# Attention exponentials over three PSUM banks instead of two in a fused attention and mixture-of-experts layer

### What does this kernel compute?

```python
qkv = jnp.einsum('bnc,cd->bnd', x, w_qkv)
...
attn = jnp.einsum('bhnd,bhmd->bhnm', q, k)
attn = jax.nn.softmax(attn, axis=-1)
out = jnp.einsum('bhnm,bhmd->bhnd', attn, v)
...
x = _layernorm(x + _L0_attn_ref(x, w_qkv, w_proj, b_proj), axis=-1)
...
s = jax.nn.sigmoid((xf @ router_w.T).astype(jnp.float32))
_, topk_idx = jax.lax.top_k(sel_scores, TOP_K)
...
x = _layernorm(x + _L0_ffn_ref(x, ...), axis=-1)
```

### What was edited?

The units of all steps, heads and batches are numbered in one running sequence and taken three at a time, across the borders of steps, windows and batches. `score_triple` computes three units with three matmuls on three strips, into banks 0 to 2 or 3 to 5 in turn, and one ACTIVATE takes 1,536 columns over the three banks. Two triples are in flight: triple k waits for the exponential of triple k-2. There are 683 triples, the last of two units. `p_sb` becomes a ring of 15 units. Turns and front pieces move: they stand only in a step whose number is divisible by three, which has two triples due, between those two, and a front piece is no longer split. So turns stand in step 1, 2 or 3 of a window and front pieces in step 4, 5 or 6.

```diff
-PAIRS_IN_FLIGHT = 3
-EXP_SLOTS = 4
+TRIPLE = 3
+P_RING = 5 * TRIPLE
...
-            p_sb = sb("p_sb", [P, EXP_SLOTS, GROUP, NC], ctx=ctx)
+            p_sb = sb("p_sb", [P, P_RING, NC], ctx=ctx)
...
-                            wait(sp, scores, count(it, PAIRS, (u + 1) * PAIRS // 2 - PAIRS))
+                            wait(sp, scores, triples_for(GROUP * (it * STEPS + (u + 1) * STEPS // 2 - STEPS)))
...
+                def score_triple(k):
+
+                    wait(pe, exps, k - 1)
+                    for i in units_of(k):
+                        s, j = divmod(i, GROUP)
+                        it, s = divmod(s, STEPS)
+                        (u, c), t = divmod(s // NT, CH), s % NT
+                        if j == 0 and c == 0 and t == 0:
+                            pe.wait_ge(q_in[u], 16 * (it + 1))
+                            pe.wait_ge(k_in[u], K_LOADS * (it + 1))
                         rows = slice(ROWS * j, ROWS * (j + 1))
-                        mm = pe.matmul(psum[:, 2 * slot(p) + hh], k_sb[rows, u, t * P:(t + 1) * P].bitcast(F32R),
+                        mm = pe.matmul(psum[:, i % (2 * TRIPLE)], k_sb[rows, u, t * P:(t + 1) * P].bitcast(F32R),
...
-                    pe.wait_ge(exps, count(it, PAIRS, 2 * s + 2))
+                    first_unit = GROUP * (it * STEPS + s)
+                    pe.wait_ge(exps, triples_for(first_unit + GROUP))
...
+                def triples_before(step):
+
+                    return min(triples_for(GROUP * (step + 1)) + 2, TRIPLES)
...
+                    for w in range(2 * OCH):
+                        turn_off = next(off for off in (1, 2, 3) if ((b * 2 * OCH + w) * NT + off) % TRIPLE == 0)
+                        for off in range(NT):
...
+                            for k in due[:-1]:
+                                score_triple(k)
+
+                            if off == turn_off and step > NT:
+                                turn(it, s // NT - 1)
+                            if off == turn_off + TRIPLE and not first:
+                                front(b, w)
+                            for k in due[-1:]:
+                                score_triple(k)
...
                             weigh(it, s)
...
+                    act.wait_ge(scores, k + 1)
+
+                    wait(act, pv, (units[-1] - P_RING) // GROUP + 1)
+                    at, bank = units[0] % P_RING, units[0] % (2 * TRIPLE)
+                    act.activation(p_sb[:, at:at + len(units), :], psum[:, bank:bank + len(units), :],
+                                   ACT.Exp).then_inc(exps, 1)
```

More of the change, by code:

```diff
@@ L676, in seq_postln_moe_kernel @@
             block = ctx.enter_context(nc.Block())
-            PAIRS = 2 * STEPS
+            UNITS = ITS * STEPS * GROUP
+            TRIPLES = -(-UNITS // TRIPLE)
             OCH = 2 * CH
@@ L681, in seq_postln_moe_kernel, with units_of, triples_for @@
             x_flat = x_t[:].rearrange("p a t c -> p (a t c)")
[L683 to L690, removed]
+            def units_of(k):
+                return range(TRIPLE * k, min(TRIPLE * (k + 1), UNITS))
+            def triples_for(units):
+                return -(-units // TRIPLE)
             def front_of(b, w):
@@ L807, in weigh @@
                         wait(pe, o_norm, count(it, OCH, o - 1))
-                    pe.wait_ge(exps, count(it, PAIRS, 2 * s + 2))
+                    first_unit = GROUP * (it * STEPS + s)
+                    pe.wait_ge(exps, triples_for(first_unit + GROUP))
                     for j in range(GROUP):
                         mm = pe.matmul(psum[32 * j:32 * j + 32, 6 + o % 2], v_w[:, u, t, j, :],
-                                       p_sb[:, s % EXP_SLOTS, j, :], start=(t == 0), stop=(t == NT - 1))
+                                       p_sb[:, (first_unit + j) % P_RING, :], start=(t == 0), stop=(t == NT - 1))
                     mm.then_inc(pv, 1)
@@ L825, in bank_taken, with front @@
                     pe.wait_ge((a_out, u_ready, x1T_out, sig_out)[stage], n + 1)
-                def front(b, w, off):
+                def front(b, w):
                     n, c, stage, bank = front_of(b, w)
-                    if off == 3:
-                        pe.wait_ge(o_norm, count(b, 2 * OCH, w))
-                    if stage == 0 and off == 4:
+                    pe.wait_ge(o_norm, count(b, 2 * OCH, w))
+                    if stage == 0:
                         turn_attn(pe, n, bank)
[L834 to L838, removed]
+                    if stage == 1:
+                        pe.wait_ge(weights_in, 16 * WEIGHTS)
+                        project(pe, n, bank, range(CT))
+                    if stage == 2:
@@ L839, in front @@
                         turn_x1(pe, n, bank)
[L840 to L844, removed]
+                    if stage == 3:
+                        router(pe, n, bank, range(CT))
+                def triples_before(step):
+                    return min(triples_for(GROUP * (step + 1)) + 2, TRIPLES)
                 def body(b, first, last):
[L847 to L853, removed]
+                    for w in range(2 * OCH):
+                        turn_off = next(off for off in (1, 2, 3) if ((b * 2 * OCH + w) * NT + off) % TRIPLE == 0)
+                        for off in range(NT):
+                            step = (b * 2 * OCH + w) * NT + off
+                            it, s = divmod(step, STEPS)
+                            due = range(triples_before(step - 1) if step else 0, triples_before(step))
+                            for k in due[:-1]:
[6 more added lines that the diff above has]
+                                score_triple(k)
@@ L856, in body @@
                             weigh(it, s)
[L857 to L860, removed]
                     if not first:
@@ L868, in _ @@
             def _(act):
[L869 to L886, removed]
+                for k in range(TRIPLES):
+                    units = units_of(k)
+                    b, s = divmod(units[0] // GROUP, 2 * STEPS)
+                    w, off = divmod(s, NT)
+                    if b and w % STAGES == STAGES - 1 and off == NT - 1 and units[0] % GROUP < TRIPLE and (
+                            (units[0] - TRIPLE) // GROUP < units[0] // GROUP):
+                        n, c, stage, bank = front_of(b, w)
+                        act.wait_ge(logits, n + 1)
+                        act.activation(sg[:], psum[:, bank, 0:CT * E].rearrange("p (t e) -> p t e", e=E),
+                                       ACT.Exp, scale=-1.0).then_inc(sig_out, 1)
+                    act.wait_ge(scores, k + 1)
[3 more added lines that the diff above has]
+                                   ACT.Exp).then_inc(exps, 1)
             @block.vector
```

### Where does the old version spend its time?

The page is one execution under the profiler, slowest core; times in us unless marked ns, Lnnn a source line. Parts: engine busy times, 40 slices in busy tenths (PEclk is TensorE's granted clock), DMA queues, the critical chain, the costliest instruction groups (busy, mean ns, idle before and its releaser), DMA issues. The chain is left out here.

```text
span 1344.8 us, 20162 instructions
## 1 busy us (share of the span) xinstructions
PE 1283.9 (95%) x7964; PEld 522.6 (39%) x7964; DVE 474.3 (35%) x1309; ACT 1087.7 (81%) x1278; POOL 99.6 (7%) x110
## 2 busy tenths in 40 slices
PE   7779999999999999999999999999997889999997
PEld 4423223333333333333333333333332556666664
DVE  4402102222321322232132323213132677666665
ACT  5559999999999999999999999999996333333332
POOL 0000001000000100000010000001000111111111
PEclk9979999999999999999999999999998899999999
DMA  6515111310411131041123104113100223333330
GB/s 208 160 39 165 48 51 53 110 37 29 130 29 49 63 110 37 29 130 29 37 75 111 37 29 126 33 36 112 43 9 32 95 81 140 141 141 138 136 141 24
DMA packets 45313, 108.24 MB, mean 80 GB/s; under 512 B 7456, under 2 KB 26784, under 8 KB 42144
## 3 DMA queue, kind: packets, MB, share of 16 engines
q1 hardware_dynamic: 44064, 102.72, 23.5%
q10 hardware_dynamic: 1152, 4.19, 0.9%
HBM read 73.08 MB, written 33.82 MB: 79 GB/s over the span
## 5 line engine op out<-in xcount | busy, mean ns | idle before, releaser
L884 ACT ACTIVATE p_sb<-psum 128x1024 f32<-128x1024 f32 x1024 | 940.9, 1085 | 17.3 <-PE psum L794 17.3
L810 PE MATMUL psum<-p_sb,v_w 128*32 128x512 f32 x4096 | 547.4, 607 | 0.7 <-ACT p_sb L884 0.7
L794 PE MATMUL psum<-q_sb,k_sb 32*128 32x512 f32 x2048 | 373.4, 496 | 11.4 <-ACT p_sb L884 11.4
L794 PEld LDWEIGHTS psum<-q_sb,k_sb 32*128 32x128 f32 x2048 | 159.8, 182 | 390.9 <-ACT p_sb L884 352.1
L1100 ACT ACTIVATE act_h<-psum 128x512 f32<-128x512 f32 x128 | 76.5, 598 | 119.5 <-PE psum L1021 117.9
L914 DVE COPY o_sb<-psum 128x512 f32<-128x512 f32 x64 | 44.3, 691 | 363.7 <-PE psum L810 363.7
L1021 PE MATMUL psum<-xh,w_hi 128*128 128x512 f32 x192 | 136.1, 709 | 7.9 <-POOL xl L998 7.9
L1043 PE MATMUL psum<-act_h,e 128*128 128x512 f32 x256 | 133.2, 604 | 7.9 <-DVE act_h L1124 7.9
L810 PEld LDWEIGHTS psum<-p_sb,v_w 128*32 128x32 f32 x4096 | 80.7, 108 | 127.3 <-issue 123.2
L917 DVE RECIPROCAL r_sb<-psum 128x16 f32<-128x16 f32 x64 | 16.5, 257 | 223.1 <-PE psum L818 223.1
L635 POOL TENSOR_TENSOR rstd<-ve,neg_half 128x4 f32<-128x4 f32 x32 | 38.9, 1214 | 604.7 <-DVE ve L563 604.7
(11 more groups left out here) (101 smaller groups left out, 786.2 us busy)
## 6 DMA issues: line engine op xcount, KB each, us to landing
q_sb<-q_rows SPq DMA_DIRECT2D x32, 512.0 KB, 3.7
parts<-comb_rows SPq DMA_DIRECT2D x8, 2048.0 KB, 7.1
q_rows<-parts SPq DMA_DIRECT2D x24, 512.0 KB, 5.0
k_rows<-parts SPq DMA_DIRECT2D x24, 512.0 KB, 5.2
k_sb<-k_rows SPq DMA_DIRECT2D x128, 96.0 KB
q_sb<-comb_rows SPq DMA_DIRECT2D x8, 1024.0 KB, 4.5
k_sb<-comb_rows SPq DMA_DIRECT2D x8, 1024.0 KB, 6.7
x_sb<-in_xT ACTq DMA_DIRECT2D x8, 512.0 KB, 5.2
```

The source lines that it names most:

```text
L794: mm = pe.matmul(psum[:, 2 * slot(p) + hh], k_sb[rows, u, t * P:(t + 1) * P].bitcast(F32R), q_sb[rows, u, c * NC:(c + 1) * NC].bitcast(F32 ...
L810: mm = pe.matmul(psum[32 * j:32 * j + 32, 6 + o % 2], v_w[:, u, t, j, :], p_sb[:, s % EXP_SLOTS, j, :], start=(t == 0), stop=(t == NT - 1))
L884: act.activation(p_sb[:, s % EXP_SLOTS, 2 * pair:2 * pair + 2, :], psum[:, 2 * slot(p):2 * slot(p) + 2, :], ACT.Exp).then_inc(exps, 1)
```

### What were the times without the change?

| what | value |
|---|---|
| time, median of 3 runs (lowest to highest) | 1347.13 us (1347.08 to 1348.02) |
| the profiled execution's own time | 1346.46 us |
| its span, first to last instruction | 1344.8 us |
| granted TensorE clock, mean | 0.984 |
| busy: TensorE / ScalarE / VectorE / GpSimd | 95% / 81% / 35% / 7% |
| attention stage, first to last exponential | 80.42 to 1028.11 us |

### What did the forecast say?

ScalarE was taken to set the pace, with some slack on TensorE. Terms of -21.5, -2.6, +0.8 and +0.3 summed to -23.0 us, so 1324.1 us was forecast, with a range of 1318 to 1336.

### What happened to the run time?

The kernel now needs 1.8% less time.

The changed kernel takes 1323.71 us (median of 4 runs, 1322.59 to 1324.32), the kernel before on the same chip 1347.58 us. The ratio is 0.9821, with a 95% interval from 0.9804 to 0.9838: faster by 23.9 us, where 23.0 was forecast. The profiled execution took 1322.59 us, with a span of 1321.0.

A forecast was written before the change was run, and what follows sets the result against it.

The forecast's parts named there:

- What bounds: In the attention stage ScalarE sets the pace, busy 199.71 of 200 us; TensorE, at 198.15, has some slack.
- The exponentials: On ScalarE in the attention stage: 1,024 steps of 0.917 us become 682 of 1.344 and one of 0.917, -21.5 us.
- `sg`: ScalarE's exponential of router logits: 14 cost 4.3 us in place of 6.9, five of them waiting 0.6 us; -2.6 us.
- TensorE's cover: TensorE's window of 14.0 us fits ScalarE's 14.34; scores come 0.06 us late in 14 projection windows, +0.8 us.
- The start: At the attention stage's start TensorE at 1.2 GHz delays ScalarE, if the clock does the same: +0.3 us.
- The sum: For the whole kernel the terms add to -23.0 us, a forecast of 1324.1 us.
- TensorE dearer: Rival, attention stage: score triples, turns and pieces hold TensorE longer, gain halved, 1328 to 1336 us; chance 0.17.
- A larger fixed part: Rival, ScalarE's exponentials: reading three banks costs some 0.03 us more per instruction, about 1344 us, no difference; chance 0.06.
- Slower, the strips: Rival, TensorE's score triples: matmuls don't run side by side, mean nears 0.60 us, slower by some 63, 1410 us; chance 0.08.

The follow-up runs named there:

- the split instructions: The changed kernel with each triple's exponential issued as three ACTIVATEs of 512 columns in place of one of 1,536: 1407.97 us.
- the doubled turn: The changed kernel with every turn's four transposes issued twice, so that a turn holds TensorE 1.03 us instead of 0.59: 1336.45 us.

### Why the prediction held, point by point

*What bounds.* ScalarE did, and still does: its busy share by stretch says so, and the split instructions show it, since each fixed part added came out in the time.

*The exponentials* (forecast -21.5 us). The step is 1.343, not 1.344: 1,024 x 0.917 - 682 x 1.343 - 0.917 = 22.2 us. The rows of one-bank and two-bank instructions were enough to price a three-bank one. The Trainium skill (ScalarE: Activation LUTs, What ACT_TABLE_LOAD costs) gives an ACTIVATE with immediate scale and bias 186 ns beside its columns, of which some 93 ns overlap back to back; that leaves 93 ns of fixed part, an estimate from the page. Here it measured 63 ns at 512 and 1,536 columns, so the measurement decides.

*`sg`* (forecast -2.6). Five windows were to wait 0.6 us; four do, each with 0.49 of idle time, 0.107 for the restart and 0.09 for itself. The fifth is the last window, where `sg` stands ahead of the last triple, and there the exponential behind it waited 0.24 us for scores instead: from 1002.36, where the one before `sg` ends, to 1003.88 is 1.52 us, for a step of 0.92, so this one costs 0.6. 4 x 0.69 + 9 x 0.09 + 0.6 = 4.2 us against 6.9: -2.7.

*TensorE's cover* (forecast +0.8). It held. Turns and transposing pieces fitted between two triples, and 0.434 was a triple's price in front of every kind of matmul. A whole projection held 1.09 us and the router 0.99 against 1.1 and 1.0. The wait in projection windows, 0.06 us, is too short to stand in a row as idle time, but the ends of the exponentials show it: in each of the 14 windows with a projection one exponential, the same each time, ends 1.40 us behind the one before it in place of 1.343, 0.8 us in all. The stage's 923.3 us less 1.45 + 681 x 1.343 + 0.92 for the exponentials, 4.2 for `sg` and 1.2 for the start leave 1.0 us for it and all else.

*The start* (forecast +0.3) was missed. ScalarE idled 0.51 and 0.38 us there instead of 0.72 and 0.66: TensorE was at its lower level for about half as long, so this term came out at -0.4. The prediction had set the condition that the clock does the same, and it did not; no run here shows why.

*The sum.* -22.2 - 2.7 + 1.0 - 0.4 = -24.3 us for the stage, where its ends give -24.4; the 0.6 that the other stages gave back, at which the forecast had nothing, leads to the 23.9. The mechanism held, but part of the closeness of 23.0 and 23.9 is luck: the missed start and these 0.6 us nearly cancel.

*The rivals.* TensorE dearer: not the case, as the doubled turn shows from the other side (0.44 us more a window halves the gain, much as the rival's 0.5 did). A larger fixed part: excluded by the step. Slower, the strips: not the case, the three matmuls of a triple start within 7 ns of each other in the trace and hold 0.43 us, whichever strip they begin at; what a matmul on a taken strip costs was measured. The Trainium skill's rule (TensorEngine Tiling, Key Properties) that a change of tiling mode drains the engine fits the 0.43 us for two and three score matmuls and 0.44 for four; the extra changes at turns and pieces cost nothing above that.

### What carries over to other kernels?

Price an instruction by the step of a long run, and get slope and fixed part from two widths of it; a wider form that the trace lacks could then be summed to within a microsecond here. When a full engine is given fewer and larger instructions, the engine that feeds it must deliver in larger portions too: count, slot by slot, how late its next delivery may come, and put odd work into the slots that have room. Two parts of a change may each lose alone and gain together, so test the square, not only the two halves.

### What did the runs show of the hardware that was not expected?

TensorE's clock fell in the middle of the stage in the kernel with triples in the old places, which none of the others did there. Busy time by stretch in that kernel, columns as in the earlier trace rows:

```profile
913.00:920.20 7.20, 5.92 (x46) 2.06 (x45) 0.00 (x0) 5.89 (x7) 0.00 (x0) 1.00 0.19 73
920.30:927.00 6.70, 6.70 (x29) 1.46 (x33) 0.69 (x1) 4.75 (x4) 2.86 (x3) 0.50 0.20 54
```

It stood at 1.2 GHz from 920.3 to 927, after a stretch in which TensorE, waiting for exponentials that its own late scores had delayed, was busy 5.92 of 7.20 us. ScalarE then idled 0.81, 1.14 and 0.96 us, 2.9 in all. That the idle time of a feeding engine was the reason is likely but was not tried. At the start of the stage the lower level lasted from 83.70 to 90.40 before the change, and in the changed kernel TensorE ran scores at 0.80 us at 85.72 and at 0.50 again by 87.84: the granted clock is 0.50 from 84 to 87 us and 1.00 again from 88.
